# Two layers with routed experts on one core: the last stage opened from stored transposed context, in two halves of rows

## What was changed

The first stage stores each group's transposed context, which it makes for itself, in a DRAM tensor, holds the normalised rows in a ring of four groups, and issues the loads of the expert weights between its own loads. The second stage loads group 0's stored context and splits it, peels 11 tiles instead of 7 off its loop, splits the layer-1 weights between the peeled tiles, and runs one Gelu on a column before its first tile. The third stage reads the transposed context from DRAM instead of transposing rows. Its first group goes in two halves of two tiles: gathers, adding (on VectorE), statistics, transposes and queries. The queries, keys and values of group 1 are made between the first slots. In the later slots two gathers go to each slot, after the slot's scores or after the values of the slot before; a group's rows are added in slot 2 instead of slot 0, the statistics follow in slot 2 instead of slot 1 and the normalising in slot 3 instead of slot 2.

The diff, cut to its core:

```diff
-            for g in range(AHEAD, G):
-                sp.wait_ge(full, full_at("c2q", g - AHEAD))
-                load(g)
-            sp.dma_start(w1_all[:, :, 0:HC * P], T["L0_ffn_w1"].rearrange("e d h -> d e h")).then_inc(experts_loaded, 16)
-            sp.dma_start(w2_all[:], T["L0_ffn_w2"].rearrange("e (j p) d -> p (e j) d", p=P)).then_inc(experts_loaded, 16)
-            with nc.allow_non_contiguous_dma("biases, one per partition"):
-                for e in range(E):
-                    sp.dma_start(w1_all[:, e, HC * P:HC * P + HC], T["L0_ffn_b1"][e].rearrange("(j p) -> p j", p=P)).then_inc(experts_loaded, 16)
-            sp.dma_start(w1_all[:, :, HC * P + HC:], T["L0_ffn_b2"].partition_broadcast(P)).then_inc(experts_loaded, 16)
+            for g in range(G):
+                sp.wait_ge(ct_ready, 3 * g + 3)
+                sp.dma_start(ctx_cols[g], q_t[:]).then_inc(ctx_stored, 16)
+                if g + AHEAD < G:
+                    sp.wait_ge(full, full_at("c2q", g))
+                    load(g + AHEAD)
+                if g == 5:
...
+                if g >= 1:
+                    act.wait_ge(ctx_stored, 16 * g)
                 act.wait_ge(full, full_at("qt", g))
                 act.copy(q_t[:], bank("qt", g)[:]).then_inc(ct_ready, 1)
...
+                if g >= KEPT:
+                    dve.wait_ge(scattered[g % KEPT], 16 * 2 * GT * (g // KEPT))
+                    dve.wait_ge(full, full_at("xt", g - KEPT))
                 dve.wait_ge(rstd2_ready, g + 1)
                 for k in range(GT):
-                    dve.tensor_scalar(XN2[:, GT * g + k, :], x_row(g, k), mv2[:, k, 0:1], rstd2[:, k:k + 1],
+                    dve.tensor_scalar(xn2[g % KEPT][:, k, :], x_row(g, k), mv2[:, k, 0:1], rstd2[:, k:k + 1],
...
+def batches_of(raw):
+    return raw[:].rearrange("p (k b t) -> p k b t", b=NB, t=S)
+def high_context(act, ctx_t, raw):
+    c = batches_of(raw)
+    act.copy(ctx_t.high[:, :, 0:NB, :], c)
+    return act.copy(ctx_t.high[:, :, NB, :], c[:, :, 0, :])
+def low_context(dve, ctx_t, raw):
+    c = batches_of(raw)
+    dve.tensor_tensor(ctx_t.low[:, :, 0:NB, :], c, ctx_t.high[:, :, 0:NB, :], ALU.subtract)
+    return dve.tensor_tensor(ctx_t.low[:, :, NB, :], c[:, :, 0, :], ctx_t.high[:, :, NB, :], ALU.subtract)
...
+                    sp.dma_start(ctx_raw[:], ctx_cols[0]).then_inc(ctx_loaded, 16)
...
+                if 3 <= n < 3 + len(layer1):
+                    low_layer1(n - 3)
+                if n == 8:
+                    dve.wait_ge(ctx_high, 1)
+                    low_context(dve, ctx_t, ctx_raw).then_inc(ctx_low, 1)
...
+            act.activation(warm[:], ident[:, 0:1], ACT.Gelu)
...
+                if n == 7:
+                    act.wait_ge(ctx_loaded, 16)
+                    high_context(act, ctx_t, ctx_raw).then_inc(ctx_high, 1)
...
+            def gather_first(ks):
                 for k in ks:
                     for choice in range(2):
                         pool.indirect_dma_start(out=back[:, choice, k, :], out_offset=None, in_=sorted_y,
+                                                in_offset=bass.IndirectOffsetOnAxis(ap=y_row_of[:, choice, k:k + 1], axis=0)
+                                                ).then_inc(gathered_0[k], 16)
+            def gather(g, ks):
+                if g == 2:
+                    pool.wait_ge(added_0, 1)
+                if g > 2:
+                    pool.wait_ge(added, g - 1)
+                for k in ks:
+                    for choice in range(2):
+                        pool.indirect_dma_start(out=(back_1 if g == 1 else back)[:, choice, k, :], out_offset=None, in_=sorted_y,
                                                 in_offset=bass.IndirectOffsetOnAxis(ap=y_row_of[:, choice, GT * g + k:GT * g + k + 1], axis=0)
-                                                ).then_inc(gathered, 16)
+                                                ).then_inc(gathered[g % 2], 16)
...
+            def root_first(half):
+                ks = slice(half * GT // 2, (half + 1) * GT // 2)
+                pool.wait_ge(x_var, half + 1)
+                pool.tensor_tensor(rstd[:, ks], var[:, ks], minus_half[:, ks], ALU.pow).then_inc(x_rstd, 1)
...
+            gather_first((0, 1, 2))
             pool.wait_ge(half_set, 1)
-            root_x(0)
+            root_first(0)
+            gather_first((3,))
+            gather(1, (0,))
+            root_first(1)
+            gather(1, (1, 2, 3))
             add_experts(1)
-            gather(2, range(GT))
+            scores_made(1)
+            gather(2, (0,))
             root_x(1)
+            values_made(0)
+            gather(2, (1,))
+            root4(0)
+            scores_made(2)
+            gather(2, (2,))
+            values_made(1)
+            gather(2, (3,))
+            root4(1)
+            add_experts(2)
+            root_x(2)
+            scores_made(3)
+            gather(3, (0,))
+            values_made(2)
+            gather(3, (1,))
+            root4(2)
             pool.wait_ge(w_loaded, 16 * 4)
-            for p in range(NT):
+            for p in range(GT, NT):
                 g, k = divmod(p, GT)
                 if k == 0 and g + 2 < G:
+                    values_made(p - 1)
+                    gather(g + 2, (2,))
+                if k == 1 and g + 2 < G:
+                    scores_made(p)
+                    gather(g + 2, (3,))
+                if k == 2 and g + 2 < G:
                     add_experts(g + 2)
-                if g + 3 < G:
-                    if k in (1, 3):
-                        pool.wait_ge(s_psum, p + 1)
-                    gather(g + 3, (k,))
-                if k == 2 and g > 0:
+                if k == 2 and g + 3 < G:
+                    values_made(p - 1)
+                    gather(g + 3, (0,))
+                if k == 2:
                     add_bias(g - 1)
-                if p > 0:
-                    root4(p - 1)
-                if k == 1 and g + 2 < G:
+                if k == 2 and g + 2 < G:
                     root_x(g + 2)
+                if k == 3 and g + 3 < G:
+                    scores_made(p)
+                    gather(g + 3, (1,))
+                root4(p - 1)
...
-            def ctx_transposes(g):
-                pe.wait_ge(loaded, 16 * (g + 1))
-                transposes(begin("ctx", g), ctx_rows)
...
+            def project_first(name, half):
+                emptied(("xna", "xnb")[half], 0)
+                HW = GW // 2
+                for n in range(J // 2):
+                    w = begin(name, 0, n)
+                    for a in range(2):
+                        j = 2 * n + a
+                        last = split_matmul(pe, w[:, a * HW:(a + 1) * HW], wq, xn_t, lambda c: c[:, j * P:(j + 1) * P],
+                                            lambda x: x[:, half * HW:(half + 1) * HW])
+                    last.then_inc(full, 1)
...
-            ctx_transposes(0)
             project_k(0, range(J))
-            for p in range(GT):
+            for p in range(GT - 1):
                 project_v(p, range(2))
+            first_transposes("xna", 0)
+            project_v(GT - 1, range(2))
+            project_first("qa", 0)
+            scores(0)
+            project_k(1, (0, 1))
+            first_transposes("xnb", 1)
+            project_k(1, (2, 3))
+            project_first("qb", 1)
+            scores(1)
+            project_k(1, (4, 5))
+            transpose_probs(0)
+            project_k(1, (6, 7))
+            values(0)
+            project_v(GT, range(2))
             pe.wait_ge(w_loaded, 16 * 4)
-            xn_transposes(0)
-            project_q(0, range(J))
+            out_projection(0)
+            scores(2)
+            transpose_probs(1)
+            project_v(GT + 1, range(2))
+            values(1)
             xn_transposes(1)
-            ctx_transposes(1)
-            for p in range(NT):
+            project_v(GT + 2, range(2))
+            out_projection(1)
+            project_q(1, (0, 1, 2, 3))
+            scores(3)
+            transpose_probs(2)
+            project_q(1, (4, 5))
+            values(2)
+            project_q(1, (6, 7))
+            out_projection(2)
+            project_v(GT + 3, range(2))
+            xn_transposes(2)
+            for p in range(GT, NT):
                 g, k = divmod(p, GT)
-                coming, ended = g + 1 < G, g > 0
+                coming = g + 1 < G
...
-                if k == 3 and g + 2 < G:
-                    ctx_transposes(g + 2)
...
+            def low_first(name, half):
+                dve.wait_ge(high_ready, HIGHS[name, 0] + 1)
+                cols = slice(half * GW // 2, (half + 1) * GW // 2)
+                dve.tensor_tensor(xn_t.low[:, cols], bank(name, 0)[:, 0:GW // 2], xn_t.high[:, cols], ALU.subtract).then_inc(free_of(name, 0), 1)
+            def low_ctx(g):
+                dve.wait_ge(ctx_high, g)
+                low_context(dve, ctx_t, ctx_raw).then_inc(ctx_low, 1)
...
+            def add_first(k):
```

(223 more changed lines are left out.)

186 lines of the change are left out of this document (90 added, 96 removed).

## The program it belongs to

```python
x = x + _L0_xattn_ref(_layernorm(x), ctx_1024, ...)   # bidirectional attention flow: c, c2q, c*c2q, c*q2c through W_l
x = x + _L0_ffn_ref(_layernorm(x), ...)               # 8 experts of width 512, the 2 best of each token, and a shared one
x = x + _L1_xattn_ref(_layernorm(x), ctx_1024, mask, ...)
x = x + _L1_ffn_ref(_layernorm(x), ...)

def _L1_xattn_ref(query_input, source_input, bias, wq, wk, wv, wo):      # 16 heads of 64
    q = jnp.einsum('bfh,hnd->bfnd', query_input, wq)
    k = jnp.einsum('bth,hnd->btnd', source_input, wk)
    v = jnp.einsum('bth,hnd->btnd', source_input, wv)
    logits = jnp.einsum('btnd,bfnd->bnft', k, q * depth ** (-0.5)) + bias
    attn = jnp.einsum('bnft,btnd->bfnd', jax.nn.softmax(logits), v)
    return jnp.einsum('bfnd,ndh->bfh', attn, wo)

def _L1_ffn_ref(x, w1, b1, w2, b2):                                       # width 512
    return jax.nn.relu(x @ w1 + b1) @ w2 + b2
```

## Where the time went without the edit

| | before |
|---|---|
| time, median of 3 runs | 1397.54 us (1397.46 to 1397.89) |
| the profiled execution: time, span | 1404.69 us, 1402.9 us |
| TensorE busy (matmul) | 1302.1 us, 93% |
| VectorE busy | 1001.3 us, 71% |
| ScalarE busy | 777.8 us, 55% |
| GpSimd busy | 535.9 us, 38% |
| mean granted clock of TensorE | 0.971 of full speed |

### One profiled run, no edit

How to read it: one execution, slowest core, us unless ns; L and a number is a source line. 1 busy time by engine, 2 the same in 40 slices (tenths; PEclk the granted TensorE clock), 3 DMA queues, 4 the chain that set the end, 5 groups by cost and what they waited for, 6 DMA issues and landing times.

```text
span 1402.9 us, 41885 instructions
## 1 busy us (share of the span) xinstructions
PE 1302.1 (93%) x16184; PEld 1143.1 (81%) x16185; DVE 1001.3 (71%) x2418; ACT 777.8 (55%) x1480; POOL 535.9 (38%) x560
## 2 busy tenths in 40 slices
PE   4999999996899999956999999999999999999977
PEld 3888888874899999945788888888888888888866
DVE  3688888866555555504888898888888888888673
ACT  2455555532655555533666666665666666666642
POOL 2366666654122222266344343434343434331000
PEclk9899999997999999977999999999999999999988
DMA  3111111702322222131001111011101110110000
GB/s 86 39 59 57 49 60 60 208 31 84 107 75 78 78 75 75 60 85 31 25 21 29 32 29 28 21 32 32 32 14 32 32 32 15 31 28 14 2 10 17
DMA packets 90349, 66.85 MB, mean 48 GB/s; under 512 B 24817, under 2 KB 81137, under 8 KB 90193
## 3 DMA queue, kind: packets, MB, share of 16 engines
q1 hardware_dynamic: 78592, 38.51, 9.7%
q0 software_dynamic: 11600, 26.10, 6.2%
HBM read 40.73 MB, written 23.86 MB: 46 GB/s over the span
## 4 chain that ended last, share of the span: by engine, by line
PE 49%; DVE 2%; POOL 2%; issue 2%; ACT 1%; DMA 0%; DVEq 0%; ACTq 0%; POOLq 0%
PE c_ps_w L83 22%; PE c_ps_w L1417 8%; PE c_ps_s L1383 5%; PE c_ps_w L1406 5%; PE c_ps_w L1434 4%; PE c_ps_w L1392 4%; PE c_ps_w L1336 2%; POOL c_back L1262 1%; DVE c_shifted L1714 0%; DVE c_r_max L1713 0%; DVE c_shifted L1711 0%; POOL k_X L1272 0%; DMA c_back<-sorted_y,k_y_row_of 0%; POOL c_back L1271 0%; DVE c_xn_rows L1683 0%
## 5 line engine op out<-in xcount | busy, mean ns | idle before, releaser
L1283 POOL TENSOR_TENSOR c_rstd<-c_var,c_minus_half 128x1 f32<-128x1 f32 x64 | 35.8, 560 | 416.5 <-DVE c_var L1694 416.5
L1262 POOL DMA_INDIRECT c_back<-sorted_y,k_y_row_of x128 | 137.7, 1076 | 65.8 <-PE c_ps_s L1383 31.3
L91 POOL DMA_INDIRECT sorted_x<-f_XN,f_slot_of x128 | 130.8, 1022 | 81.1 <-PE a_ps_w L749 30.5
L1417 PEld LDWEIGHTS c_ps_w<-c_wo,c_o_t 128*128 128x128 f32 x1024 | 124.8, 196 | 23.6 <-ACT c_o_t L1566 19.9
L1417 PE MATMUL c_ps_w<-c_wo,c_o_t 128*128 128x128 f32 x1024 | 129.9, 282 | 13.8 <-ACT c_o_t L1566 10.3
L1055 PE MATMUL d_ps_y<-e_w_all,d_h_t 128*128 x1136 | 138.1, 275 | 0.3 <-ACT d_h_t L1009 0.3
L1055 PEld LDWEIGHTS d_ps_y<-e_w_all,d_h_t 128*128 128x128 f32 x1136 | 132.8, 192 | 0.5 <-issue 0.5
L940 POOL DMA_DIRECT2D sorted_y<-d_y_rows x71 | 52.0, 733 | 210.6 <-DVE d_y_rows L971 206.4
L1538 ACT ACTIVATE c_q_t<-c_ps_w 128x512 f32<-128x512 f32 x128 | 74.6, 601 | 94.6 <-PE c_ps_w L83 93.1
L1711 DVE TENSOR_TENSOR c_shifted<-c_ps_s,c_mask 128x1024 f32<-128x1024 f32 x64 | 78.4, 1224 | 52.1 <-PE c_ps_s L1383 51.1
L1009 ACT ACTIVATE d_h_t<-d_ps_h,d_biases 128x256 f32<-128x256 f32 x284 | 111.4, 475 | 4.4 <-PE d_ps_h L83 4.2
(11 more groups left out here) (238 smaller groups left out, 3556.6 us busy)
## 6 DMA issues: line engine op xcount, KB each, us to landing
d_x_rows<-sorted_x SPq DMA_DIRECT2D x71, 128.0 KB, 2.1
sorted_y<-d_y_rows POOLq DMA_DIRECT2D x71, 128.0 KB, 2.2
k_X<-in_x SPq DMA_DIRECT2D x16, 256.0 KB
a_q_rows<-in_ctx SPq DMA_DIRECT2D x16, 256.0 KB
c_ctx_rows<-in_ctx SPq DMA_DIRECT2D x16, 256.0 KB
out<-k_X SPq DMA_DIRECT2D x16, 256.0 KB, 2.4
sorted_x<-f_XN,f_slot_of POOLq DMA_INDIRECT x128
e_w_all<-in_L_ffn_w SPq DMA_DIRECT2D x1, 2048.0 KB
```

The costliest lines, as they stand in the source:

```text
L91: pool.indirect_dma_start(out=sorted_x, out_offset=bass.IndirectOffsetOnAxis(ap=slot_of[:, choice, t:t + 1], axis=0), in_=XN2[:, t, :], in ...
L1262: pool.indirect_dma_start(out=back[:, choice, k, :], out_offset=None, in_=sorted_y, in_offset=bass.IndirectOffsetOnAxis(ap=y_row_of[:, cho ...
L1417: last = pe.matmul(w[:, 0:D], o_t[:, j, :], wo[:, j, :], start=(j == 0), stop=(j == J - 1))
```

## On the chip

The kernel now needs 1.5% less time.

| | before | after |
|---|---|---|
| time, median | 1397.72 us (1397.46 to 1397.97, 4 runs) | 1374.53 us (1373.84 to 1375.87, 4 runs) |
| after / before | | 0.9845, 95% interval 0.983 to 0.986 |
| span of the traced execution | 1402.9 us | 1372.4 us |
| TensorE busy | 1302.1 us, 93% | 1290.7 us, 94% |

The kernel is 23.2 us faster. The two traces lie 30.5 us apart, so the first trace of before is some 7 us longer than before's usual execution.

A forecast was written before the change was run, and what follows sets the result against it. It took GpSimd's chain of gathers to set the opening's waits and TensorE, busy 45.56 of 45.84 us, to bound steady groups. Sum: 1397.5 - 25 (opening) - 3 (transposes) - 1.5 (table load, splits) = 1368 us, range 1358 to 1378.

The forecast's parts named there:

- The large term: Opening of the last stage: first context wait gone, group 0 started on two tiles, group 1's products later; about 25 us gained.
- The forecast's way there: Opening of the last stage: first half normalised near 616.5, first scores near 624, fifth slot's near 670 against about 695.5 before.
- 30 us of idle time: Opening of the last stage: not all 30 us of idle time come back, as the first slots keep their softmax chain.
- the three waits that it names: Opening of the last stage: TensorE waits for context, group 0's rows and group 1's rows, 8.9 + 9.9 + 6.8 = 25.6 us.
- four transposes less in a group, 3 us: Steady groups of the last stage: 0.44 us less a group, 6 us in 14 groups, half of it counted.
- The rival, rows normalised half a group later: Last stage: transposes wait 2.5 us in 12 or so groups, costing 30 us, ending near 1401 us; chance of slower 0.05.
- Loads, tables and weight splits in the stages ahead, 1.5 us: Ahead of the last stage: Gelu table load before the expert stage and earlier layer-1 splits may give 1 to 2 us.
- the stores of the context hide: First stage: storing the transposed context should hide; no cost was put in the sum.

## Afterwards

### Why the prediction was right, and where it missed

The prediction was 1368 us (1358 to 1378), as 1397.5 - 25 - 3 - 1.5; measured were 1374.53 us. The large term held, one of the small ones had the wrong sign, and one was undersized. It is partly luck that the sum came within 7 us: the 3 us that did not come were in part made up by a term of 1.5 us that measured 2 to 5.

**Main cause of the gain: the opening of the last stage.** From the last tile of the expert stage to the fifth slot's softmax it took 97.2 and 95.7 us in two traces of before, and 72.3 us after: 23.4 to 24.9 us less, where 25 were predicted, and the kernel is 23.2 us faster. (A slot handles one tile of 128 rows, a group four.) The forecast's way there held too: the first scores were done 23.3 us after the expert stage where it put them at 24.4, and the fifth slot's 69.0 us after it where it put them at 70.4. It speaks of 30 us of idle time, though; the three waits that it names add up to 25.6. Three parts add up to the gain, each from a run:

| kernel | opening, us |
|---|---|
| before, two traces | 97.2, 95.7 |
| last stage in its old order, context read ready-made | 94.6 |
| new order of work, group 0 in one piece and added on VectorE | 81.5 |
| the change: new order, group 0 in two halves | 72.3 |

- *The stored context*: 1 to 2.5 us, where two traces of before differ by 1.5. The wait for the context of 8.9 us was one of the three long ones of the opening, but it lay beside GpSimd's gathers, not on the chain. With the context ready and the old order, the wait for the normalised rows grew from 9.9 to 18.5 us and the time was 1394.52 us.
- *The order*: 13.1 us. Before, TensorE's fixed order asked for group 1's normalised rows ahead of the first scores. GpSimd was through with these rows only after 24 gathers, 1.25 us apart: the 16 of groups 0 and 1, with its adding of each group behind its eight, and then the eight of group 2, which stood in its order ahead of the root that normalising group 1 needs. VectorE had the variances of group 1 ready at 640.1 us, and the root came 8.6 us later. Now the roots of group 0 and group 1 no longer stand behind the next group's eight gathers, VectorE adds group 0, and TensorE asks for group 1's rows two slots later. No run takes these three one by one, so which of them gives how much of the 13.1 us stays open.
- *The halves*: 9.2 us of the opening. The prediction put no price of their own on them; with group 0 in one piece the kernel took 1380.23 us, 5.7 us more than after the change.

The wait of group 1's rows for the root, before the change: a row of VectorE's timeline, then three of the chain that ended last.

```profile
639.96 0.17 DVE L1676 TENSOR_SCALAR c_var<-c_mv 128x4 f32<-128x4 f32 x1
```

```profile
638.88 1.03 POOL c_back L1262
...
648.69 1.06 POOL c_rstd L1279
...
649.86 2.93 DVE c_xn_rows L1683 x4
```

**The step that failed: four transposes less in a group, 3 us.** The prediction read steady groups (those in the middle of the last stage) as bound by TensorE, since it was busy for 45.56 of 45.84 us, and counted half of the 0.44 us that the transposes take. They went (TensorE's busy time fell to 45.13 us), but the group took 45.9 us, as long as before. After the change VectorE is 1 us late at the border of two groups; that holds back the softmax, the softmax holds back ScalarE's copy of the values, and the copy the output projection, where TensorE waits 0.77 us. Before, the transposes held the scores back by about as much as VectorE would have been late without them. A wait of 0.29 us was left, as one step of that softmax took 1.55 us instead of 1.22 beside GpSimd's adding. The busy share hid it: 99% busy, with work that came ahead of a wait. With 1.1 us of VectorE's work (the low part of the next context) moved one slot on, the groups took 45.10 us and the kernel 1361.08 us; so the transposes' time could be had, and more.

**The rival, rows normalised half a group later, did not occur.** The prediction said that the transposes would then wait 2.5 us in each group. They waited for no steady group's rows, and with adding and normalising in their old slots, on the stored context, the groups took 45.82 us against 45.92: in sum the order is worth 0.1 us. The later theory that normalising in the last slot had eaten the gain is half of the matter. With normalising in its old slot VectorE starts the new group's softmax 0.58 us late instead of 1.02, but adding in its old slot then stretches a step of that softmax from 1.22 to 1.69 us, and TensorE waits as long, 0.78 us against 0.77.

**Loads, tables and weight splits in the stages ahead, 1.5 us.** The expert stage fell from 252.5 and 255.4 us to 250.3 us: the splits of the last stage's weights, which had held up one tile by 2.6 and 4.2 us, are spread over the tiles and hold up none. Of the earlier load of the Gelu table (1.28 us on ScalarE) nothing is to be seen: from the first tile of the stage to the third it took 11.2 and 12.6 us before and 11.7 us after. So this term was undersized, at 2 to 5 us. The first stage shows no gain: the expert stage opened at 347.17 and 338.78 us in the two traces of before, and between 341.56 and 343.05 us in the four traces of kernels with the new first stage. That is 2.8 to 4.3 us later than in the second trace of before, so whether the stores of the context hide, as the prediction had it, stays open. What makes the first stage of before vary by 8 us stays open as well. The first trace was one with a long first stage, and its span of 1402.9 us against a median of 1397.5 us said that something in it was unusual.

Where the gain stands, after against the mean of the two traces of before: first stage -0.1, expert stage -3.6, opening -24.2, the rest +2.0 us, in sum -25.9 us of span; the medians lie 23.2 us apart.

### What to carry to other kernels

An engine that is busy 99% of the time need not be the bound: look at what ends its few short waits, in every group. Work removed ahead of such a wait turns into a longer wait, until the engine behind it is relieved; here 1.1 us of VectorE's work moved out of a crowded slot brought 10 us by the traces and 13.4 us by the medians, where the transposes alone brought nothing.

In an opening, take away what the first useful slot asks for and does not need. The longest waits in the list are not each a gain: those that run beside the chain only hand their time to the next wait. Look also for a short step that others wait for and that stands behind the next group's work on its engine: here a root of 1.06 us came 8.6 us after its input was ready, behind eight gathers.

### What the runs showed of the hardware

VectorE and GpSimd slowed each other on rows in SBUF. The normalising of four tiles took 2.84 us in a group of the kernel before, where it ran beside a gather's issue and an addition on GpSimd, and 1.11 us after the change, in a slot where GpSimd was idle:

```profile
907.44 2.84 DVE L1683 TENSOR_SCALAR c_xn_rows<-k_X,c_mv,c_rstd 128x128 f32<-128x128 f32 x4
```

```profile
933.41 1.11 DVE L1894 TENSOR_SCALAR c_xn_rows<-k_X,c_mv,c_rstd 128x128 f32<-128x128 f32 x4
```

The gather's issue that overlaps it, and the softmax step ahead of it, took 1.91 us in place of 0.95:

```profile
906.19 1.91 POOL L1262 DMA_INDIRECT c_back<-sorted_y,k_y_row_of  x1 [0.30 <-issue]
```

GpSimd's addition behind it took 1.29 us there, as it does elsewhere. The Trainium skill's page "SBUF — State Buffer", section "SBUF: two separate sides", says that the two engines share one pair of ports, taken as an exclusive lock for a whole instruction; the two traces agree for the normalising and the gather's issue, which stretched where they met and not where they did not; the addition did not stretch. The time that VectorE saved so, 1.7 us in a group, did not shorten the group: part of it came back in the third slot, where a softmax step beside GpSimd's adding takes 1.92 us after the change and 1.22 before, and VectorE is still late at the border of two groups.
